# PixArt block on eight cores: K and V of batch 1 in quarters between the heads, K through DRAM, batch 0's last layer norm within the heads

## The diff under test

- K and V of batch 1 that are not made before the heads are dealt out in quarters (one of the four contraction chunks of a piece at a time), one or two between heads, beginning seven heads ahead; V pieces 4 and 5 included.
- K goes through DRAM: high and low parts of a block of 128 rows are stored with two transfers, then read back into the stack with three, in place of twelve from SBUF to SBUF.
- The products of the values of four heads are still done as one whole block, written in the plan as two halves with the same place.
- The output projection, the addition and the layer norm of x2 are split by batch; batch 0's run between heads 19 and 28. The first four hidden chunks are computed for batch 0 while batch 1's layer norm runs.
- The last two chunks of the MLP's second product are done together. The MLP weights' splits are placed anew, the low parts of all chunks two heads or more behind the high ones. The sums have eight buffers, not six.
- The context is loaded and its statistics made beginning with the last, shorter tile; the first V tile begins with the weights' high part alone.

```diff
-K_DMAS = 16 * 3 * HPF
...
-LATE_LOW = ["v"] + list(range(8, MC))
+LATE_LOW = ["v"] + list(range(MC))
 LEAD = 7
+SPLIT_HID = 4
...
-SUM_BUFFERS = 6
+SUM_BUFFERS = 2 * HPF
...
-            s.append(("kstack", 0, u // 2))
+            s += [("kstore", 0, u // 2), ("kstack", 0, u // 2)]
...
-    filler = {-7: keys(1, 1, 1), -5: values(1, 4), -3: values(1, 5),
-              8: keys(1, 2, 0), 10: keys(1, 2, 1), 12: keys(1, 3, 0), 14: keys(1, 3, 1),
-              5: [("mod", 4)], 7: [("modturn", 4)], 17: [("mod", 5)], 19: [("modturn", 5)],
-              28: [("cproj", 0)], 30: [("cproj", 1)]}
-    stacks = {HPF * f + HPF - 1: [("kstack", 1, f)] for f in range(FC)}
-    loads = {3: [0, 1], 6: ["mod5"], 16: [2, 3], 18: [4, 5], 20: [6, 7]}
-    splits = {10: 0, 12: 1, 20: 2, 21: 3, 23: 4, 25: 5, 27: 6, 29: 7}
-    blocks = {HPF * (u + 1) + 1: u for u in range(UNITS - 1)}
+    filler = (keys(1, 1, 1) + [("kstore", 1, 1)] + values(1, 4) + values(1, 5) + [("mod", 4)] + keys(1, 2, 0) + [("modturn", 4)]
+              + keys(1, 2, 1) + [("kstore", 1, 2)] + keys(1, 3, 0) + keys(1, 3, 1) + [("kstore", 1, 3)])
+    stacks = {HPF * f + HPF - 1: ("kstack", 1, f) for f in range(FC)}
+    loads = {4: [0, 1, "mod5"], 15: [2, 3, 4, 5, 6, 7]}
+    highs = {8: (0, 0), 9: (0, 1), 10: (1, 0), 11: (1, 1), 20: (2, 0), 21: (2, 1), 22: (3, 0), 23: (3, 1),
+             25: (4, 0), 26: (4, 1), 27: (5, 0), 28: (5, 1)}
+    later = {15: [("mod", 5)], 16: [("modturn", 5)], 19: [("cproj0", 0)], 20: [("cproj0", 1)], 21: [("cproj0", 2)],
+             22: [("cproj0", 3), ("x2add", 0)], 24: [("x2turn", 0), ("x2_st", 0)], 25: [("x2_rs", 0, 0), ("x2_rs", 0, 1), ("cproj1", 0)],
+             26: [("x2_rs", 0, 2)], 27: [("x2_norm", 0)], 28: [("x2back", 0)], 29: [("cproj1", 1)]}
+    blocks, after = {}, {}
+    for u in range(UNITS - 1):
+        h = HPF * (u + 1) + 1
+        halves = (h, h)
+        for part in range(2):
+            blocks.setdefault(halves[part], []).append(("PV", u, part))
+        after[halves[1] + 1] = ("ca", u)
+
+    def fill(n):
+        while filler and (n or filler[0][0] not in ("Kc", "Vc")):
+            n -= filler[0][0] in ("Kc", "Vc")
+            s.append(filler.pop(0))
...
+        s += blocks.get(h, [])
         if (h + 3) % HPF == 0 and 0 <= (h + 3) // HPF < UNITS:
             s.append(("NT", (h + 3) // HPF))
-        if h in blocks:
-            s.append(("PV", blocks[h]))
-        if h >= 0:
-            s += filler.get(h, [])
-        s += stacks.get(h, [])
+        fill(2 if 0 <= h < 7 else 1)
+        s += later.get(h, [])
+        if h in stacks:
+            s.append(stacks[h])
         for n in loads.get(h, []):
             s.append(("load", n))
-        if h in splits:
-            split(splits[h])
+        if h in highs:
+            s.append(("high",) + highs[h])
+        if h - 2 in highs:
+            s.append(("split",) + highs[h - 2])
...
-    s += [("PV", UNITS - 1), ("ca", UNITS - 1), ("cproj", 2), ("cproj", 3)]
+    u = UNITS - 1
+    s += ([after[HEADS]] if HEADS in after else []) + [("PV", u, 0), ("PV", u, 1), ("cproj1", 2), ("hid0", 1), ("ca", u), ("cproj1", 3), ("x2add", 1), ("hid0", 0),
+          ("x2turn", 1), ("x2_st", 1), ("hid0", 2), ("hid0", 3)]
     load(10, 11, 12, 13, 14, 15)
-    s += [("x2turn", 0), ("x2turn", 1), ("x2_ln",), ("x2back", 0), ("x2back", 1)]
+    high(6)
+    high(7)
+    s += [("x2_rs", 1, part) for part in range(RSQRT_PARTS)] + [("x2_norm", 1), ("x2back", 1)]
 
     ahead = 3
     for c in range(ahead):
         s.append(("hid", c))
         if c > 0:
             s.append(("hid_low", c - 1))
-    high(8)
-    split(8)
-    high(9)
+    split(6)
...
+    nt_rows = bank[STACK:ROWS, 3, 3 * N:4 * N]
+    M_BANKS, TS_BANK, PV_BANK = (0, 4), 2, 6
+    CPROJ_BANK, HID_BANK, EARLY_BANK = (0, 1, 4, 5), (6, 7, 4, 5), 7
...
-                for t, (at, rows) in enumerate(TILES):
+                for t in ORDER:
+                    at, rows = TILES[t]
...
+        def store_k(bt, f):
+            sp.wait_ge(sm["k_lo_done"], NTH[("K", bt, f, 1)])
+            for i, part in enumerate((k_hi, k_lo)):
+                sp.dma_start(dram["k_parts"][bt, i, f * P:(f + 1) * P, :], part[:, f % 2, :].bitcast(F32)
+                             ).then_inc(k_stored[bt][f], 16)
+
         def stack_k(bt, f):
 
+            sp.wait_ge(k_stored[bt][f], 2 * 16)
             if bt == 0:
                 sp.wait_ge(sm["mod_mm"], 4)
             else:
                 sp.wait_ge(sm["ts_mm"], 2 * HPF * (f + 1))
-            for i, part, done in ((0, k_hi, "k_hi_done"), (2, k_hi, "k_hi_done"), (1, k_lo, "k_lo_done")):
-                sp.wait_ge(sm[done], NTH[("K", bt, f, 1)])
-                for r in range(HPF):
-                    sp.dma_start(k_stack[i * HD:(i + 1) * HD, HPF * f + r, :].bitcast(F32),
-                                 part[r * HD:(r + 1) * HD, f % 2, :].bitcast(F32)
-                                 ).then_inc(k_landed[bt][f], 16)
+            for i, part in enumerate((0, 1, 0)):
+                sp.dma_start(k_stack[i * HD:(i + 1) * HD, HPF * f:HPF * f + HPF, :].bitcast(F32),
+                             dram["k_parts"][bt, part, f * P:(f + 1) * P, :].rearrange("(h d) s -> d h s", d=HD)
+                             ).then_inc(k_landed[bt][f], 16)
 
         load("ctx0")
...
+        def hid_batch(pe, c, bt):
+
+            out = bank[:, HID_BANK[c], 0:2 * T].rearrange("p (i t) -> p i t", i=2)[:, :, cols(bt)]
+            for k in range(FC):
+                ks = slice(k * P, (k + 1) * P)
+                pe.matmul(out, w(c, "hi")[:, 0, ks], m_parts[:, k, :, cols(bt)], start=(k == 0), stop=False)
+                last = pe.matmul(out[:, 0, :], w(c, "lo")[:, 0, ks], m_parts[:, k, 0, cols(bt)], start=False, stop=(k == FC - 1))
+            return last
...
+                    if piece != ("V", 0, 0):
+                        weights_ready(pe, "v")
                     pe.wait_ge(sm["t_lo"], CT * bt + t + 1)
                     freed(BEFORE[piece])
+                if piece == ("V", 0, 0):
+                    if c < FC - 1:
+                        continue
+                    weights_high(pe, "v")
+                    for k in range(FC):
+                        pe.matmul(out, c_hi[:, k, at_t:at_t + n], w("v", "hi")[:, k, :], start=(k == 0), stop=False)
+                        pe.matmul(out, c_lo[:, k, at_t:at_t + n], w("v", "hi")[:, k, :], start=False, stop=False)
+                    weights_ready(pe, "v")
+                    for k in range(FC):
+                        mm = pe.matmul(out, c_hi[:, k, at_t:at_t + n], w("v", "lo")[:, k, :], start=False, stop=(k == FC - 1))
+                    mm.then_inc(sm["v_mm"], 1)
+                    continue
...
-                    pe.wait_ge(k_landed[bt][head // HPF], K_DMAS)
+                    pe.wait_ge(k_landed[bt][head // HPF], 3 * 16)
...
+            elif kind == "cproj0":
+                f, = arg
+                pe.wait_ge(landed["cproj"], 16)
+                pe.wait_ge(sm["ca_added"], FC)
+                if f == 0:
+                    freed(LAST_OF["cross", EARLY_BANK])
+                product(pe, bank[:, EARLY_BANK, f * N:(f + 1) * N], lambda c: w("cproj", "raw")[:, c, f * P:(f + 1) * P],
+                        lambda c: ca[:, c, cols(0)], FC).then_inc(sm["c0_mm"], 1)
+            elif kind == "cproj1":
                 c, = arg
-                pe.wait_ge(landed["cproj"], 16)
                 pe.wait_ge(sm["ca_added"], FC + c + 1)
                 if c == 0:
                     pe.wait_ge(sm["neg_done"], HEADS)
                 for f in range(FC):
-                    mm = pe.matmul(bank[:, CPROJ_BANK[f], 0:T], w("cproj", "raw")[:, c, f * P:(f + 1) * P], ca[:, c, :],
+                    mm = pe.matmul(bank[:, CPROJ_BANK[f], 0:N], w("cproj", "raw")[:, c, f * P:(f + 1) * P], ca[:, c, cols(1)],
                                    start=(c == 0), stop=(c == FC - 1))
                     if c == FC - 1:
-                        mm.then_inc(sm["c_mm"], 1)
+                        mm.then_inc(sm["c1_mm"], 1)
...
+            elif kind == "hid0":
+                c, = arg
+                weights_ready(pe, c)
+                pe.wait_ge(sm["m_split0"], 1)
+                if c == 0:
+                    pe.wait_ge(sm["ca_ready"], UNITS)
+                elif c >= 2:
+                    pe.wait_ge(sm["x2_ready"], 2 * FC)
+                hid_batch(pe, c, 0)
...
+                if c == MC - 2:
+                    continue
                 pe.wait_ge(sm["h_split"], c + 1)
                 for f in range(FC):
-                    out, fs = bank[:, f, 0:2 * T], slice(f * P, (f + 1) * P)
-                    pe.matmul(out, w(c, "hi")[:, 1, fs], h_parts[c % 3][:], start=(c == 0), stop=False)
-                    mm = pe.matmul(out[:, 0:T], w(c, "lo")[:, 1, fs], h_parts[c % 3][:, 0, :], start=False, stop=(c == MC - 1))
+                    for k in ((c - 1, c) if c == MC - 1 else (c,)):
```

(79 more changed lines are left out.)

146 lines of the change are left out of this document (62 added, 84 removed).

## The program it belongs to

```python
c_proj = silu(c) @ W_mod + b_mod
shift_a, scale_a, gate_a, shift_m, scale_m, gate_m = split(c_proj, 6)
qkv = (_ln(x) * (1 + scale_a) + shift_a) @ W_qkv + b_qkv
x = x + gate_a * (softmax(q @ k.T * scale) @ v @ W_proj + b_proj)      # self-attention
q_c = _ln(x) @ W_qc + b_qc
k_c, v_c = split(_ln(context) @ W_kvc + b_kvc, 2)                      # 722 context tokens
x = x + softmax(q_c @ k_c.T * scale) @ v_c @ W_cproj + b_cproj         # cross-attention, x2
h = gelu((_ln(x) * (1 + scale_m) + shift_m) @ W_mlp1 + b_mlp1)         # 512 to 2048
x = x + gate_m * (h @ W_mlp2 + b_mlp2)
```

## Baseline

| | us |
|---|---|
| median of 3 runs | 289.23 (288.58 to 289.76) |
| the profiled execution, its own time | 289.45 |
| span of its slowest core (core 0) | 287.6 |
| spans of the cores | 277.8 to 287.6 |
| mean granted TensorE clock of the cores | 0.915 to 0.949 |
| busy on core 0: TensorE, VectorE, ScalarE, GpSimd | 245.2, 148.2, 110.9, 61.8 |

### One profiled run, no edit

How to read it: one execution, slowest core, us unless ns; L and a number is a source line. 1 busy time by engine, 2 the same in 40 slices (tenths; PEclk the granted TensorE clock), 3 DMA queues, 4 the chain that set the end, 5 groups by cost and what they waited for, 6 DMA issues and landing times.

```text
span 287.6 us, 5338 instructions; the slowest of 8 cores (277.8 to 287.6 us)
## 1 busy us (share of the span) xinstructions
PE 245.2 (85%) x2074; PEld 217.7 (76%) x2074; DVE 148.2 (52%) x348; ACT 110.9 (39%) x240; POOL 61.8 (21%) x63
## 2 busy tenths in 40 slices
PE   0047999999999999999989986999879945999992
PEld 0045778658999997998779886988769835999992
DVE  2399310047566547432574655256932266668645
ACT  2042232145444432232144554245845304657630
POOL 0030000028100000000023323433854602125500
PEclk9999999999999999999975998679755985999999
DMA  6999999100065556106704599046700391000001
GB/s 153 280 336 361 333 304 312 71 0 0 2 144 131 82 141 142 27 15 156 285 9 108 125 312 193 23 103 211 285 2 0 137 389 63 0 2 0 0 2 57
DMA packets 13598, 38.09 MB, mean 132 GB/s; under 512 B 2790, under 2 KB 4966, under 8 KB 11758
## 3 DMA queue, kind: packets, MB, share of 16 engines
q1 hardware_dynamic: 13142, 37.64, 44.5%
q10 hardware_dynamic: 432, 0.11, 0.2%
HBM read 26.95 MB, written 0.41 MB: 95 GB/s over the span
## 4 chain that ended last, share of the span: by engine, by line
PE 68%; DVE 11%; DMA 8%; SPq 6%; ACT 4%; issue 2%; DVEq 0%; ACTq 0%
PE bank L273 8%; SPq L456 6%; PE bank L704 5%; PE bank L523 5%; PE bank L525 4%; PE bank L524 4%; DMA c_raw<-in_ctx_dram 4%; PE bank L787 4%; PE bank L280 4%; PE bank L539 3%; PE bank L721 3%; PE bank L679 3%; PE bank L540 3%; PE bank L541 3%; DMA k_stack<-k_lo 3%
## 5 line engine op out<-in xcount | busy, mean ns | idle before, releaser
L1228 POOL TENSOR_TENSOR sums<-probs 128x300 f32<-128x300 f32 x32 | 27.3, 856 | 111.3 <-ACT probs L901 111.2
L704 PEld LDWEIGHTS bank<-q_stack,k_stack 104*128 104x128 f32 x192 | 31.1, 234 | 5.0 <-ACT probs L901 2.3
L901 ACT ACTIVATE probs<-bank 128x300 f32<-128x300 f32 x64 | 24.7, 418 | 23.5 <-PE bank L704 22.0
L704 PE MATMUL bank<-q_stack,k_stack 104*128 104x100 f32 x192 | 32.0, 315 | 1.6 <-ACT probs L901 1.4
L1108 DVE TENSOR_REDUCE neg_top<-bank 100x1 f32<-100x724 f32 x32 | 28.5, 906 | 8.8 <-PE bank L679 8.7
L1209 POOL TENSOR_TENSOR mlp_lo<-mlp_raw,mlp_hi 128x512 fp32r<-128x512 f32 x16 | 20.7, 1315 | 23.1 <-ACT mlp_hi L809 23.1
L512 PE MATMUL bank<-identity,c_raw 128*128 128x128 f32 (+1 forms) x48 | 8.5, 339 | 19.3 <-DVE c_raw L977 18.1
L1025 DVE SCALAR_TENSOR_TENSOR k_lo<-bank,bias,k_hi 128x362 fp32r<-128x362 f32 (+1 forms) x16 | 9.5, 594 | 27.0 <-ACT k_hi L834 27.0
L539 PE MATMUL bank<-c_hi,wk_hi 128*128 128x362 f32 (+1 forms) x64 | 22.3, 349 | 0.6 <-ACT v L827 0.4
L512 PEld LDWEIGHTS bank<-identity,c_raw 128*128 128x128 f32 (+1 forms) x48 | 7.4, 184 | 19.7 <-issue 18.1
L679 PE MATMUL bank<-k_stack,q_stack 96*100 96x362 f32 x64 | 19.3, 394 | 3.5 <-DMA k_stack<-k_lo 2.4
(11 more groups left out here) (148 smaller groups left out, 507.2 us busy)
## 6 DMA issues: line engine op xcount, KB each, us to landing
mlp_raw<-in_w_mlp_dram SPq DMA_DIRECT2D x16, 512.0 KB, 6.7
mod_raw<-in_w_chunks_dram SPq DMA_DIRECT2D x6, 1024.0 KB, 19.0
k_stack<-k_hi SPq DMA_DIRECT2D x64, 90.2 KB, 2.4
k_stack<-k_lo SPq DMA_DIRECT2D x32, 90.2 KB, 2.2
c_raw<-in_ctx_dram SPq DMA_DIRECT2D x10, 256.0 KB, 6.1
wv_raw<-in_w_chunks_dram SPq DMA_DIRECT2D x1, 1024.0 KB, 14.3
wq_raw<-in_w_chunks_dram SPq DMA_DIRECT2D x1, 1024.0 KB, 21.4
wsk_raw<-in_w_chunks_dram SPq DMA_DIRECT2D x1, 1024.0 KB, 24.3
```

Source lines behind the costliest of these rows:

```text
L704: mm = pe.matmul(bank[0:n, TS_BANK + t // 3, (t % 3) * N:(t % 3 + 1) * N], k_stack[:, head, at_t:at_t + n], q_stack[:, head, cols(bt)], st ...
L1228: pool.tensor_tensor(sums[:, h % SUM_BUFFERS], p[:, 0:3, :], p[:, 3:6, :], ALU.add).then_inc(sm["sum_done"], 1)
```

## A guess before measuring

The prediction took TensorE to bound the kernel from the cross-attention heads on, through its waits and the clock that falls behind them. 289.2 us less 9.4 us of waits and 3 us of clock gave 277 us, range 269 to 285.

## Measured

The kernel now needs 1.7% more time.

The changed kernel takes 294.21 us (293.56 to 295.52, 4 runs) against 289.5 us before: a ratio of 1.017, 95% interval 1.0121 to 1.022. It is slower by about 5 us, where 277 us was forecast. The profiled execution took 295.52 us, with spans of 281.3 to 293.5 us and a mean granted clock of 0.923 to 0.946. Executions in which the cores of one die were over 1% slower than the others at a lower clock are left out of the ratios and of the means over several executions; the profiled execution before the change just counts as one, but its cores took 283.2 us in the mean, and those of 16 later executions 283.4 us.

The account below looks back on a forecast made before the run.

Parts of the forecast that it names:

- 9.4 us of waits: TensorE's waits from the cross-attention heads on: 2.4 + 1.5 + 2 + 4 + 0.5 - 1 = 9.4 us to be won.
- Quarters give back about 2 us: Between heads: negated-maxima waits (2.5 and 1.2 us) sit where whole K and V pieces bunch; quarters win about 2 us.
- The last layer norm within the heads gives 4 us: At the last layer norm's waits (4.1, 1.8 us): chain about 1.7 us shorter, four half chunks fill 2.4 us; together 4 us.
- 1 us for narrower products: In the sum of TensorE's waits: the narrower products cost back 1 us.
- The wait for K goes, and 1.5 us with it: At K of batch 1: three issues and an early store remove 2.4 us; MLP weights no longer queue, about 1.5 us more.
- the forecast 3.9 us: K of batch 1 through DRAM: the 2.4 us wait and the 1.5 us from MLP weights no longer queued.
- The rival in the prediction: At four K blocks: DRAM round trip arrives late, TensorE stands 2 to 3 us each, clock falls; 292 us, slower chance 0.05.
- The final product of two chunks at once, 0.5 us: At the kernel's end: doing two chunks at once lets VectorE's 3.5 us closing chain start earlier, 0.5 us net.
- 3 us of the clock saved: In stretches following or holding TensorE idle time, some 37 us at the lower clock: denser work saves 3 us.

## Looking back

### Why the prediction was wrong

**The cause of the slowdown: quarters that use one PSUM bank twice between the same two heads.** 277 us was forecast, from 9.4 us of waits and 3 us of clock saved; the changed kernel took 294.21 us against 289.5 (ratio 1.017). With nothing altered but that no piece begins between the two heads in which a piece of K or V ended, it took 286.91 us, a ratio of 0.9896. All filler pieces of the heads (K, V and `mod`) go through PSUM bank 7. Dealt out strictly by count, one quarter ends a K piece and the next, or the `mod` products, starts the following piece at once. It must wait until ScalarE and VectorE have copied the bank: 0.57 us for `k_hi`, 0.60 us for `k_lo` and the hand-overs, 1.4 us in all; 0.7 to 0.8 us behind a V piece. The scores of the next head come behind it in TensorE's program and start only after it. In the kernel before, whole pieces stood heads apart and the copy ran under a head's own products; what counts is less how much work stands between two heads than where a piece ends.

The page "Perfetto Trace Analysis" of the Trainium skill says under "Matmuls" that independent matmul groups should rotate through different PSUM banks, so that copying out one overlaps the next group's products. No run here tried a second bank. What the traces show agrees with the rule's reason: with one bank and a head put between the groups, so that the copy ran beside other products, TensorE's waits for the bank from 128 to 180 us fell from 5.9 to 2.6 us.

**The clock doubled it.** The stage from head 0 to 14 shrank by 6.4 us when the pieces were kept apart, of which 2.8 us is idle time of TensorE (6.2 to 3.4 us). The rest is the clock: 6.8 us at its lower level in the changed kernel, none without the collisions, worth half of that, 3.4 us. The clock fell on all eight cores, though no wait of TensorE in this stage was longer than 1.4 us on any.

**"Quarters give back about 2 us": this step failed.** It looked only at how evenly the work is spread, and did not follow one bank through the plan to see who must copy it before its next use. The sign was wrong: the collisions of the quarters as dealt cost 2.7%, 1.017 against 0.9896. The term also rested on a misreading. The waits for the negated maxima, 2.5 and 1.2 us, were put down to whole K and V pieces bunched between heads. But on the core these rows were read from (core 0 of the kernel before), the last K product began at 186.6 us, and 2.7 of the 3.7 us lie behind 188 us. Ahead of the longest, 1.6 us, stand two low parts of the MLP weights that VectorE makes before the maximum and its turn (start, us, what):

```profile
206.39 2.06 DVE mlp_lo L1013 x2
208.46 0.83 DVE neg_top L1108
209.38 0.69 DVE nt_parts L1116
```

**"The last layer norm within the heads gives 4 us": wrong in sign too.** The shorter chain and the filled gap came as forecast in kind (the stage between the last head and the first output product 20.6 to 18.6 us, half of what was named). But the work moved out of the gap was counted as nearly free in the heads: 1 us for narrower products and nothing for VectorE. With it put back behind them, the time fell from a ratio of 1.017 to 1.0072: heads 14 to 31 became 2.0 us shorter, although TensorE's wait for K grew by 1.6 us there. In the changed kernel's chain VectorE's statistics, reciprocal root and normalisation share the critical path with the maxima; how much is theirs and how much TensorE's narrower projection costs was not taken apart. And the stage behind the first output product became 2.0 us shorter, because the clock is at its low level for 5.2 us of it in the changed kernel and for 0.6 us otherwise.

**"The wait for K goes, and 1.5 us with it": the wait did not go.** In the changed kernel TensorE stood 3.3 us for K of the last block; before, it stood 2.4 us for an earlier one. Twelve issues of 0.6 us became three, but the store had to land first (4.2 us) and then the read-back (7.1 us). In the mean of the cores the wait for K between heads 20 and 31 grew from 0.4 to 2.4 us. The 1.5 us named beside it, for MLP weights that no longer queue, stood on no wait of TensorE. Put alone into the old kernel the route took 288.4 us, a ratio of 0.9903, which is 2.8 us for the slowest core. That this is near the forecast 3.9 us is luck: the wait grew to 3.7 us, the heads 20 to 31 became 2.7 us longer, and the mean of the eight cores did not fall (283.8 us against 283.4 us); the cores only came closer together. The rival in the prediction, a round trip that comes too late at each of four K blocks and makes 292 us, was half right: the late K is there, above all at the last block (the wait is there on every core), but without that loss.

**"The final product of two chunks at once, 0.5 us": nothing.** Behind the first output product the kernel takes 39.9 us with it, where the layer norm is behind the heads, and 40.0 us before. The closing chain of VectorE is 3.53 us in both. It starts 1.2 us ahead of TensorE's last wide product where it was 0.3 us, and these 0.9 us go to a wait of 1.0 us for the last hidden chunk that was not there before.

**"3 us of the clock saved": none as dealt.** The time at the lower level, mean of the cores, went from 39.2 to 38.5 us. Denser work was expected and more waits came, with the clock behind them. With the pieces kept apart it was 33.7 us, 5.5 us less, which is worth 2.8 us; so denser work did save clock once the collisions were gone.

**A gain was left out of the sum.** The first V tile was not named in the prediction. Alone in the old kernel it took 286.29 us, a ratio of 0.9891: it takes away a wait of 0.71 us on most cores, and the time in which the following products ran at 0.43 us each instead of 0.23 us fell from 4.3 to 2.3 us in the mean of the cores. The two are worth some 1.7 us (an estimate: the wait and half of the 2.0 us), where the first maximum came 1.9 us earlier.

The parts together: 0.9891 for the first tile, 0.9903 for K's route, 1.0098 for the layer norm (1.017 / 1.0072) and 1.0277 for the colliding pieces (1.017 / 0.9896) multiply to 1.017. That they meet the measured ratio so closely is luck, as each has an uncertainty of 0.4 to 0.7%. In the mean of the eight cores the same parts give -2.7, +0.4, +1.7 and +7.0 us, together +6.4 us, where the change made +3.9 us (283.4 to 287.3 us). So a gain of 2.5 us is not named by any of them; 1.8 us of it lie ahead of the first maximum (3.7 us in the whole change, 1.9 us by the first tile). Quarters kept apart were never run against whole pieces with all else equal, so what they win by themselves is open.

### What to carry to other kernels

When work is cut finer to fill an engine, follow the buffer, not the amount: mark where each piece ends, who empties its bank and how long that takes, and put other work of at least that length before the next piece that uses it. Price work that is moved off a gap at the place where it lands, by the engine that is on the chain there. And before adding up waits, look at how long the same instruction takes behind each of them: where it doubles, the slow stretch that follows costs half of its length on top of the wait.

### What was not expected of the hardware

- The clock column shows nothing of the start. Before 30.8 us, the rows of the stretches say 1.00 on core 0 of the kernel before, while a 512-column product takes 0.43 us, against 0.23 us later. The duration of a known instruction was the better clock.
- A wait of about 0.7 us ahead of the first V tile went with 4.3 us of slow products in the mean of the cores; without it, 2.3 us. But one core ran them at full speed at once behind a wait of 0.91 us, so the wait is not a sure cause on any single core. The kernel became 1.1% faster without it (ratio 0.9856 to 0.9927).
- Many short waits went with a fall of the clock: 6.2 us idle of 43.1 us in heads 0 to 14, none of the waits longer than 1.4 us, and 6.8 us at the lower level on every core; with 3.4 us idle of 36.7 us, none. The sum of the idle time alone does not decide it, for the kernel before had 3.1 us idle of 35.9 us and 11.9 us at the lower level.
- Shortening a gap did not shorten the slow stretch behind it. With 6.7 us idle between the last head and the first output product, the products behind it ran at full clock nearly from their start (0.8 us of the stage at the lower level); with 3.4 us idle, 5.2 us of the following stage were at the lower level.
